# Last layer: one variance for two norms in a row

**Profiler page.** The page is one execution under the profiler, slowest core; times in us unless marked ns, Lnnn a source line. Parts: engine busy times, 40 slices in busy tenths (PEclk is TensorE's granted clock), DMA queues, the critical chain, the costliest instruction groups (busy, mean ns, idle before and its releaser), DMA issues.

```text
span 3135.9 us, 40110 instructions
## 1 busy us (share of the span) xinstructions
PE 2709.0 (86%) x14665; PEld 1172.3 (37%) x14738; DVE 2335.6 (74%) x2621; ACT 1882.8 (60%) x3556; POOL 1623.4 (52%) x993
## 2 busy tenths in 40 slices
PE   6699998986668898889988588889986899999996
PEld 3133333442222332333333154323322555555553
DVE  3888873538999999999999633367784788888883
ACT  3366666135447767777777443177773666777774
POOL 3121210123588888887887810245564655666562
PEclk6799999996678999988889699889998999999998
DMA  4123110021113222221222110011110110111110
GB/s 108 32 45 51 34 33 2 0 69 49 29 41 68 44 46 46 60 59 35 44 50 49 46 79 1 1 27 27 27 27 12 25 24 14 25 25 25 25 25 28
DMA packets 79730, 114.29 MB, mean 36 GB/s; under 512 B 16271, under 2 KB 49423, under 8 KB 78107
## 3 DMA queue, kind: packets, MB, share of 16 engines
q1 hardware_dynamic: 68268, 103.06, 13.7%
q0 software_dynamic: 11264, 8.66, 2.1%
HBM read 37.69 MB, written 17.33 MB: 18 GB/s over the span
## 4 chain that ended last, share of the span: by engine, by line
PE 51%; DVE 26%; ACT 10%; issue 7%; POOL 3%; DMA 1%; POOLq 0%; DVEq 0%; SPq 0%; another core or an unknown queue 0%; ACTq 0%
DVE layer_mamba_state L1422 12%; DVE psum L1411 7%; PE psum L1190 3%; PE psum L2711 3%; PE psum L1280 3%; PE psum L834 3%; PE psum L2774 2%; PE psum L2744 2%; DVE layer_peak L775 2%; PE psum L2270 2%; PE psum L2725 2%; PE psum L2785 2%; PE psum L965 2%; PE psum L814 2%; ACT layer_mamba_decay L1363 2%
## 5 line engine op out<-in xcount | busy, mean ns | idle before, releaser
L1458 POOL TENSOR_TENSOR layer_mamba_state<-layer_mamba_state,layer_mamba_c 128x1024 f32<-128x1024 f32 x320 | 781.5, 2487 | 229.6 <-DVE layer_mamba_state L1422 225.0
L1422 DVE TENSOR_TENSOR_SCAN layer_mamba_state<-layer_mamba_decay,psum 128x1024 f32<-128x1024 f32 x320 | 731.4, 2286 | 35.9 <-DVE psum L1411 0.5
L1280 PE MATMUL psum<-layer_mamba_state,two_to_one 128*64 128x512 f32 x1280 | 404.5, 715 | 14.1 <-POOL layer_mamba_state L1458 14.0
L775 DVE TENSOR_REDUCE layer_peak<-psum 128x2 f32<-128x1024 f32 x256 | 308.3, 1220 | 73.0 <-PE psum L746 68.4
L848 ACT ACTIVATE layer_exps<-psum 128x1024 f32<-128x1024 f32 x256 | 256.0, 1023 | 153.9 <-PE psum L814 153.9
L142 ACT ACT_TABLE_LOAD x172 | 220.7, 1283 | 78.3 <-DVE layer_stats L3035 25.9
L1363 ACT ACTIVATE layer_mamba_decay<-layer_mamba_delta_wide,layer_weights 128x511 f32<-128x511 f32 x384 | 251.3, 712 | 24.1 <-DMA layer_mamba_delta_wide<-layer_mamba_delta 14.5
L1411 DVE TENSOR_TENSOR psum<-psum,layer_mamba_u_wide 128x1024 f32<-128x1024 f32 x192 | 236.3, 1231 | 21.9 <-DMA layer_mamba_u_wide<-layer_mamba_work 9.3
L3107 POOL TENSOR_TENSOR layer_qk<-layer_qk,layer_v_between 128x1024 f32<-128x1024 f32 x64 | 151.0, 2359 | 145.0 <-DVE layer_v_between L3009 143.0
L1373 ACT ACTIVATE layer_mamba_c<-psum 128x512 f32<-128x512 f32 x192 | 113.2, 589 | 157.3 <-PE psum L1238 155.3
L2913 ACT ACTIVATE layer_p<-psum,layer_stats 128x128 f32<-128x128 f32 x512 | 181.7, 386 | 38.5 <-issue 21.7
(11 more groups left out here) (359 smaller groups left out, 5765.6 us busy)
## 6 DMA issues: line engine op xcount, KB each, us to landing
layer_mamba_delta_wide<-layer_mamba_delta SPq DMA_DIRECT2D x96, 128.0 KB, 2.3
layer_mamba_u_wide<-layer_mamba_work SPq DMA_DIRECT2D x96, 128.0 KB, 2.3
attn<-layer_mamba_delta SPq DMA_DIRECT2D x64, 128.0 KB
attn<-layer_mamba_work SPq DMA_DIRECT2D x64, 128.0 KB
layer_v_between<-layer_v SPq DMA_DIRECT2D x16, 512.0 KB, 4.4
qk_dram<-layer_qk_parts SPq DMA_DIRECT2D x16, 384.0 KB, 3.0
layer_q_rows<-qk_dram SPq DMA_DIRECT2D x96, 64.0 KB
layer_k_rows<-qk_dram SPq DMA_DIRECT2D x96, 64.0 KB
```

Of the source, the lines that this page charges most:

```text
L775: dve.tensor_reduce(self.peak[s][:, block, 2 * g:2 * g + 2], c.psum[:, at:at + 2, :], AX.X, ALU.max).then_inc(self.maxed, 1)
L1280: e = pe.matmul(c.psum[j * HALF:(j + 1) * HALF, self.sum_banks[h], :], c.two_to_one[:, :], self.state[i % len(self.state)][:, j, :], start ...
L1422: dve.tensor_tensor_scan(state, decay, self.fill.rearrange("p j t -> p (j t)"), 0.0, ALU.mult, ALU.add).then_inc(self.scanned, 1)
L1458: pool.tensor_tensor(state, state, self.both(self.c_wide[turn % self.C_BUFFERS][:, :]), ALU.mult).then_inc(self.multiplied, 1)
```

**Starting point.**

- median of 3 runs: 3130.73 us (3128.44 to 3133.91)
- profiled execution, its own time: 3137.26 us
- its span: 3135.9 us
- TensorE busy (PE): 2709.0 us, 86%
- VectorE busy (DVE): 2335.6 us, 74%
- ScalarE busy (ACT): 1882.8 us, 60%
- GpSimd busy (POOL): 1623.4 us, 52%
- mean granted TensorE clock: 0.898 of full speed

**Reference program.**

```python
xn = _layernorm(x)                           # (x - m) / sqrt(v + 1e-5)
# in _L3_attn_ref, with x = xn
x = x + _mamba(_layernorm(x, ln1_g, ln1_b), ...)
h = _layernorm(x, ln2_g, ln2_b)
h = relu(h @ w1.T + b1)
x = x + h @ w2.T + b2
```

**Patch.** The opening norm and the block's first norm become one class, `NormTwice`. It centres `x` once and takes one variance, and computes two inverse roots from it. VectorE multiplies the centred sequence by each; both results read the same PSUM bank. The planned times of the stage are set anew with it, and there is one more constant.

```diff
+        c.eps_squared = buf("eps_squared", [P, 1])
...
+        pool.memset(c.eps_squared[:, :], LN_EPS * LN_EPS).then_inc(made, 1)
...
-    start=85.0, pace=4.2, item=0.0, spread=-3.82, c_spread=-3.0, copy=-2.0, decay=-4.5, conv=((0.26, 0.8, 1.22, 1.81),),
-    x=(2.5,), z=2.25, z_gate=2.83, proj=3.46, keep=3.54, split=3.77, cast=3.96, rest=4.35, last=4.87, dt=4.34, soft=4.45,
-    log=5.29, u=(5.85,), send_delta=(6.45,), send_u=(7.74,), multiply=3.9, sum=9.95, gate=1.92, back=2.05, out=2.47)
+    start=85.0, pace=4.21, item=0.0, spread=-4.22, c_spread=-3.23, copy=-2.0, decay=-3.64, conv=((-0.44, 0.8, 1.22, 1.81),),
+    x=(2.5,), z=2.25, z_gate=2.99, proj=3.36, keep=4.03, split=4.26, cast=4.45, rest=4.84, last=5.44, dt=5.2, soft=4.8,
+    log=5.78, u=(6.03,), send_delta=(6.94,), send_u=(8.2,), multiply=4.52, sum=9.96, gate=1.99, back=1.88, out=2.26)
...
-NORMS3 = (-10.9, -7.9, 3.72)
-STEPS3 = (-0.64, 1.31, 3.76, 6.34, 7.1, 9.25, 10.13)
-HIDDEN_PACE3 = 0.56
+NORMS3 = (-11.05, 3.72)
+TWICE3 = (1.31, 3.76, 6.34, 6.86, 7.08, 8.7, 9.25, 9.92, 10.9)
+STEPS3 = (-0.7, 1.94, 4.52, 6.34, 7.1, 9.25, 10.13)
+HIDDEN_PACE3 = 0.65
...
+class NormTwice:
...
+    def pe(self):
...
+        for b in range(SEQS):
+            start = self.times(b)
+            yield start
+            at = self.banks.take((self.name, "centred", b), start, start + TWICE3[7] + 0.9)
+            c.wait_bank(at)
+            pe.matmul(c.psum[:, at, :], c.centre[:, :], self.src(b), start=True, stop=True).then_inc(self.centred, 1)
+            c.bank_read[at] = self.scaled, 2 * (b + 1)
+            now = start + TWICE3[1]
+            yield now
+            at = self.banks.take((self.name, "var", b), now, start + TWICE3[3] + 0.8)
+            hold.wait_ge(self.squared, b + 1)
+            c.wait_bank(at)
+            pe.matmul(c.psum[:, at, :], c.mean_of[:, :], self.scratch[0], start=True, stop=True).then_inc(self.var_made, 1)
+            c.bank_read[at] = self.logged, 2 * (b + 1)
+
+    def act(self):
...
+            hold.wait_ge(self.scaled, 2 * b)
+            hold.wait_ge(self.centred, b + 1)
+            act.activation(scratch, self.bank("centred", b), ACT.Square).then_inc(self.squared, 1)
...
+            act.activation(scratch, self.bank("var", b), ACT.Ln, bias=c.eps[:, :]).then_inc(self.logged, 1)
...
+            act.activation(again, self.bank("var", b), ACT.Ln, bias=c.eps_squared[:, :], scale=1.0 + LN_EPS).then_inc(self.logged, 1)
+            for i, of in enumerate((scratch, again)):
...
+                act.activation(of, of, ACT.Exp, scale=-0.5).then_inc(self.inverse_made, 1)
...
+            act.activation(self.again(b), self.again(b), ACT.Identity, bias=self.bias).then_inc(self.biased, 1)
+
+    def dve(self, free, value):
...
+            dve.tensor_tensor(self.out(b), self.bank("centred", b), scratch, ALU.mult).then_inc(self.scaled, 1)
...
+            dve.scalar_tensor_tensor(self.again(b), self.bank("centred", b), self.gain, again, ALU.mult, ALU.mult).then_inc(
+                self.scaled, 1)
...
-        self.opening = NormBeside(c, ctx, self.banks, "norm3", lambda b: x[:, b, :], lambda b: xn[:, b, :],
-                                  lambda b: PLAN3.front(b, NORMS3[0]))
-        self.first = NormBeside(c, ctx, self.banks, "norm1", lambda b: xn[:, b, :], lambda b: self.normed[b % 2][:, :],
-                                lambda b: PLAN3.front(b, NORMS3[1]), w["ln1_g"], w["ln1_b"])
+        self.first = NormTwice(c, ctx, self.banks, "norm1", lambda b: x[:, b, :], lambda b: xn[:, b, :],
+                               lambda b: self.normed[b % 2][:, :], lambda b: PLAN3.front(b, NORMS3[0]), w["ln1_g"], w["ln1_b"])
```

More of the change, by code:

```diff
@@ L228, in pool @@
         pool.tensor_tensor(c.centre[:, :], c.ident[:, :], c.mean_of[:, :], ALU.subtract).then_inc(made, 1)
-        c.constants = 18
+        pool.memset(c.eps_squared[:, :], LN_EPS * LN_EPS).then_inc(made, 1)
+        c.constants = 19
         hold.wait_ge(made, c.constants - 1)
@@ L2477, in dve, with __init__, bank @@
                 dve.scalar_tensor_tensor(out, centred, self.gain, self.scratch, ALU.mult, ALU.mult).then_inc(self.scaled, 1)
+class NormTwice:
+    def __init__(self, c, ctx, banks, name, src, out, again, times, gain, bias):
+        self.c, self.banks, self.name, self.src, self.out, self.again, self.times = c, banks, name, src, out, again, times
+        self.gain, self.bias = gain, bias
+        self.scratch = [c.buffer(ctx, f"{name}_scratch{i}", [P, SEQ])[:, :] for i in range(2)]
+        sem = lambda part: c.sem(ctx, f"{name}_{part}")
+        self.centred, self.var_made = sem("centred"), sem("var_made")
+        self.squared, self.logged, self.inverse_made, self.biased = (sem(n) for n in ("squared", "logged", "inverse_made", "biased"))
+        self.scaled, self.done = sem("scaled"), self.biased
+    def bank(self, what, b):
+        return self.c.psum[:, self.banks.given[self.name, what, b], :]
+    def pe(self):
+        c, pe, hold = self.c, self.c.pe, self.c.pe_hold
+        hold.wait_ge(c.constants_made, c.constants)
+        for b in range(SEQS):
[13 more added lines that the diff above has]
+    def act(self):
+        c, act, hold = self.c, self.c.act, self.c.act_hold
+        scratch, again = self.scratch
+        for b in range(SEQS):
+            start = self.times(b)
+            yield start + TWICE3[0]
+            hold.wait_ge(self.scaled, 2 * b)
+            hold.wait_ge(self.centred, b + 1)
+            act.activation(scratch, self.bank("centred", b), ACT.Square).then_inc(self.squared, 1)
+            yield start + TWICE3[2]
+            hold.wait_ge(self.var_made, b + 1)
+            c.table(EXP_LN_TABLE)
+            act.activation(scratch, self.bank("var", b), ACT.Ln, bias=c.eps[:, :]).then_inc(self.logged, 1)
+            yield start + TWICE3[3]
+            c.table(EXP_LN_TABLE)
+            act.activation(again, self.bank("var", b), ACT.Ln, bias=c.eps_squared[:, :], scale=1.0 + LN_EPS).then_inc(self.logged, 1)
+            for i, of in enumerate((scratch, again)):
+                yield start + TWICE3[4 + i]
+                hold.wait_ge(self.logged, 2 * b + 1 + i)
+                c.table(EXP_LN_TABLE)
+                act.activation(of, of, ACT.Exp, scale=-0.5).then_inc(self.inverse_made, 1)
+            yield start + TWICE3[8]
+            hold.wait_ge(self.scaled, 2 * (b + 1))
+            act.activation(self.again(b), self.again(b), ACT.Identity, bias=self.bias).then_inc(self.biased, 1)
+    def dve(self, free, value):
+        dve, hold = self.c.dve, self.c.dve_hold
+        scratch, again = self.scratch
+        for b in range(SEQS):
+            yield self.times(b) + TWICE3[6]
+            hold.wait_ge(self.inverse_made, 2 * b + 1)
+            dve.tensor_tensor(self.out(b), self.bank("centred", b), scratch, ALU.mult).then_inc(self.scaled, 1)
+            yield self.times(b) + TWICE3[7]
+            hold.wait_ge(free, value(b))
+            hold.wait_ge(self.inverse_made, 2 * b + 2)
+            dve.scalar_tensor_tensor(self.again(b), self.bank("centred", b), self.gain, again, ALU.mult, ALU.mult).then_inc(
+                self.scaled, 1)
@@ L2493, in __init__ @@
         self.mamba = mamba = Mamba(c, ctx, w, loaded, setup.conv, 1, 8, SEQS, ("",), PLAN3, self.banks, 5, (7,))
-        self.opening = NormBeside(c, ctx, self.banks, "norm3", lambda b: x[:, b, :], lambda b: xn[:, b, :],
-                                  lambda b: PLAN3.front(b, NORMS3[0]))
-        self.first = NormBeside(c, ctx, self.banks, "norm1", lambda b: xn[:, b, :], lambda b: self.normed[b % 2][:, :],
-                                lambda b: PLAN3.front(b, NORMS3[1]), w["ln1_g"], w["ln1_b"])
+        self.first = NormTwice(c, ctx, self.banks, "norm1", lambda b: x[:, b, :], lambda b: xn[:, b, :],
+                               lambda b: self.normed[b % 2][:, :], lambda b: PLAN3.front(b, NORMS3[0]), w["ln1_g"], w["ln1_b"])
         self.second = NormBeside(c, ctx, self.banks, "norm2", lambda b: out[:, b, :], lambda b: self.inner[:, :],
-                                 lambda b: PLAN3.after(b, NORMS3[2]), w["ln2_g"], w["ln2_b"])
+                                 lambda b: PLAN3.after(b, NORMS3[1]), w["ln2_g"], w["ln2_b"])
         self.hidden_made, self.more_made = c.sem(ctx, "hidden_made"), c.sem(ctx, "more_made")
@@ L2505, in __init__ @@
         self.residual_added, self.more_added = c.sem(ctx, "residual_added"), c.sem(ctx, "more_added")
-        play(merged(mamba.pe(self.mamba_input, lambda u: w["w_out"]), self.opening.pe(None),
-                    self.first.pe(self.opening.done), self.second.pe(self.residual_added), self.pe_mlps()))
-        play(merged(mamba.act(lambda u: out[:, u, :]), self.opening.act(), self.first.act(), self.second.act(),
+        play(merged(mamba.pe(self.mamba_input, lambda u: w["w_out"]), self.first.pe(), self.second.pe(self.residual_added), self.pe_mlps()))
+        play(merged(mamba.act(lambda u: out[:, u, :]), self.first.act(), self.second.act(),
```

(4 more changed lines are left out.)

**Effect.** The edit saved 0.85% of the run time.

The changed kernel takes 3103.99 us (median of 4 runs, 3103.38 to 3107.37), against 3131.19 us before (4 runs). The ratio is 0.9915, with a 95% interval of 0.9898 to 0.9933: 27 us faster. The profiled execution has a span of 3102.4 us, where before it was 3135.9 us.

What follows compares the result with a forecast made beforehand. It took TensorE to bound the last layer's Mamba stage. From 3130.7 us it took 10 us off the start and 10 us off the other six sequences, giving 3111 us, between 3101 and 3125.

Steps and rivals of the forecast that it cites:

- TensorE bounds the stage: Last layer's Mamba stage: TensorE busy 33.38 and 33.22 us of 35 us windows; shortening its stream shortens the stage.
- Each sequence loses 2.4 us of TensorE: Mamba stage, per sequence: one centring and one variance product go, each two matrix instructions of about 596 ns.
- About 10 us come off the start: Stage filling: sequence 0 ready about 4 us sooner, convolutions starting near 2021 instead of 2031.10, gaining about 10 us.
- The new order costs a third of the steady gain: Other six sequences: new order of decays, spreads and bank use exposes waits, leaving about two thirds of 14.4 us, 10 us.
- the steady term: Other six sequences: at most 6 x 2.4 = 14.4 us off TensorE, counted as 10 us after waits.
- The way to the other side: Eight units: VectorE waiting and PSUM banks held about 3 us longer in each eat the 20 us, ending near 3135 us.

**Why the prediction was right in direction and range, and wrong in two of its terms.**

It said 3111 us, between 3101 and 3125; the kernel takes 3104 us. The main cause of the measured gain is that the second norm is gone from the stream of TensorE, which bounds this stage: TensorE has two products less for each sequence, runs at half clock for less time (20.5 instead of 35.3 us of the steady part), and starts the convolutions 10.2 us earlier. Fusing the norms alone, with the planned times left as they were, gave about 20 of the 27 us (3110.6 us, ratio 0.9937).

The traces split the stage's gain so. Filling is 8.8 us shorter, of which 6.7 us also came when only the second norm of sequence 1 was planned later. The steady part is 18.1 us shorter: 6.0 us come with the new planned times alone, 12.1 us with the fusion on top of them. Of these, the two products put back once bring 6.8 us back; of the other 5.3 us, 4.1 us are busy time of TensorE, with 6.8 us less at the low clock, and 1.3 us idle time.

**TensorE bounds the stage.** Right. From the first scan to that of the eighth sequence TensorE is busy 18.6 us less and the stretch is 18.1 us shorter, while VectorE has 215 us of work in both. In the changed kernel, with two more of each of the two products for six sequences, 20 us came back (3126.3 us).

**Each sequence loses 2.4 us of TensorE.** This term was mis-sized. It multiplied four instructions by their recorded 596 ns. Back to back such an instruction takes 0.43 us of the chain of waits, since its recorded duration overlaps the next one's. The pair of products is then worth 1.7 us, and six sequences 10.3 us by this estimate, not 14.4 us. The 48 instructions of the run just named cost 0.42 us each. The Trainium skill bears on it: "TensorE: Matmul & The Clock Gate", section "Wait — 56ns, not 53.3ns?", has back-to-back matmuls of 512 columns start 215.7 ns apart at 2.4 GHz. The trace agrees: in the kernel before, the bf16 product that spreads B and C (L1238), recorded at about 0.4 us, takes 0.22 us of the chain. Each f32 instruction takes twice that.

**About 10 us come off the start.** Right in mechanism and nearly in size. The convolutions begin 10.2 us sooner after the first centring, and the first scan 8.8 us sooner. With only sequence 1's second norm planned behind the convolutions of sequence 0, and both norms kept, filling was already 6.7 us shorter and the kernel took 3125.0 us. Most of this gain was an order that the fusion removed by the way, together with a clock that came back to full sooner (after 13.7 us instead of 23.9 us).

**The new order costs a third of the steady gain.** This step failed, and with the wrong sign. The new planned times alone, with both norms kept, gave 6 us (ratio 0.9981); on top of the fused norm they gave about 7 us, which is not clear of noise by itself. The steady part of the two norms is 6.0 us shorter with the new times: TensorE is busy 9.3 us less, with 14.8 us less at the low clock, and idles 3.3 us more. On top of the fused norm that part is 5.2 us shorter, of which 4.0 us are idle time. The new times also change what TensorE waits for in the steady part. First before, then after (what waited, for what: us in total, times, longest):

```profile
PE psum L1220 <- ACT layer_mamba_bc L1326: 6.3, 7, 1.7
PE psum L1220 <- ACT layer_mamba_bc L1330: 3.9, 7, 0.6
PE psum L1238 <- ACT layer_mamba_c L1373: 3.4, 8, 1.1
```

```profile
PE psum L2443 <- ACT layer_norm_scratch L2453: 5.9, 5, 1.2
PE psum L1240 <- DVE psum L1413: 3.9, 4, 1.3
PE psum L1295 <- DVE layer_mamba_x L1435: 2.5, 1, 2.5
```

Before, TensorE waits 10.2 us in all for ScalarE's copies inside the split of B and C (L1220). In the changed kernel these waits are 0.4 us; others took their place, of the same total. It is the new times that move them: with the fused norm and the old times they are 8.8 us, with both norms and the new times 3.0 us.

**The clock was left out of the sum.** In the kernel before, stretches with idle time of TensorE close together were followed by a lower clock. Windows of the kernel before:

```profile
2150.00:2157.00 7.00, 5.60 (x18) 1.45 (x14) 6.58 (x5) 6.90 (x11) 4.26 (x3) 1.00 0.00 0
2157.00:2160.00 3.00, 3.00 (x7) 0.99 (x4) 1.83 (x1) 2.94 (x5) 1.62 (x2) 0.50 0.00 0
...
2191.00:2198.00 7.00, 5.48 (x15) 1.54 (x15) 6.69 (x4) 6.90 (x12) 4.27 (x3) 1.00 0.00 0
2198.00:2201.00 3.00, 3.00 (x6) 0.79 (x6) 2.45 (x2) 2.92 (x6) 1.62 (x2) 0.50 0.00 0
```

TensorE idles for some 1.5 us in 7 us, and then runs about 3 us at 0.50 of its speed, which is 1.2 instead of 2.4 GHz. Before, the clock falls seven times in the steady part, about once for each sequence. After, one stretch of 109 us has no such fall:

```profile
2144.00:2253.00 109.00, 103.18 (x288) 34.79 (x285) 88.11 (x59) 85.51 (x141) 64.07 (x31) 1.00 0.13 29
```

Low-clock time in the steady part fell from 35.3 to 20.5 us; at half speed that is up to 7.4 us. The account of TensorE's 18.6 us closes within about 2 us: 22 fewer recorded instructions of the norms at 0.43 us are 9.5 us, nine convolutions that moved into the filling 3.9 us, and the clock up to 7.4 us. Each of the two changes brought the low-clock time down to 20.5 us alone: the new times with both norms kept, and the fused norm with the old times. With both norms and the new times TensorE is busy 9.3 us less than before, in the same count five convolutions that moved ahead (2.2 us) and up to 7.4 us of clock. All this rests on one trace of each kernel. Which of the waits brings the clock down was not isolated: with the fused norm and the old times those at L1220 stay at 8.8 us, and still the low-clock time is 20.5 us.

That the steady term came out near the products' share was luck: 14.4 us, too high by the recorded durations, was cut by a third to 10 us for waits that did not come, and 10.3 us is what the products are worth at 0.43 us each. The steady part gave 18.1 us. What the sum lacked is the clock, which both the new times and the fusion bettered, and a gain from the new times where it had counted a loss.

**The way to the other side** was that later decays and earlier spreads leave VectorE waiting and hold banks longer, for 24 us in all. Nothing of that size showed: in the changed kernel TensorE waited 3.9 us for VectorE's fills (L1240), and its idle time stayed at 18 us.

With the old times, the products put back once cost only 4 to 8 us (ratio 0.9951 against 0.9937, intervals that overlap), where 24 instructions at 0.43 us are 10.3 us. Under those times part of the products' work fell into idle time: in the steady part TensorE is busy 12.6 us longer and idle 6.2 us less. That part is then still 6.5 us shorter than with both norms. So with either set of times the products make about half of the fusion's steady gain.

The other half, 5 to 7 us, is idle time only for 1.3 to 1.7 us. The rest is busy time of TensorE, with 7 to 8 us less at the low clock, which is worth up to 4 us. What stays open is why the clock is low for less time without the second norm's chain. No run keeps that chain's waits without its products.

**What to carry to other kernels.**

Price a matrix instruction by its spacing in the chain of a busy stretch, not by its recorded duration: here 0.43 against 0.60 us. Where one engine bounds a stage in a fixed order, look first for an instruction at the head of its stream that waits for something its successors do not need; moving one norm by 8 us of planned time was worth 6 us with no work removed. And count the waits of the bound engine by their place as well as by their sum, since closely spaced ones were followed by half clock; which of them it takes was not shown.

**What the runs showed of the hardware.**

In a stage where TensorE is over 93% busy, its clock still fell to half. In the two stretches shown it had idled for 1.4 and 1.5 us of the 7 us before; with the fused norm and the old times it fell after 1.25 us in 7 us as well. No waiting time on TensorE in the steady part of before is longer than 1.7 us.

More work on TensorE went with less low-clock time in one order and with more in another. Under the new times it was 20.5 us in the changed kernel, 13.7 us with 20 more instructions in the steady window, and 13.7 us again with 40 more. Under the old times 20 more instructions went with 27.3 us, against 20.5 us without them. Each figure is of one trace.
